# One run of 71 expert blocks in the first layer of a two-layer mixture kernel, with ScalarE scaling the picked results

## The chip, the cores and the metric

The kernel runs on one core of a Trainium2 chip. The metric is the device time of one execution in microseconds (us). The kernel before took 704.65 us (median of 3 runs, 702.89 to 705.10). "PE" is TensorE, "DVE" VectorE, "ACT" ScalarE, "POOL" GpSimd and "SP" SyncE, whose queue starts most DMAs.

## The reference, cut to what matters

`x` holds 8 sequences of 512 tokens of 128 channels: 4096 tokens, 32 tiles of 128. Two layers follow each other; each adds to `x` an attention-like part and a mixture of 8 experts, both computed from the layer-normed `x`.

```
xn = layernorm(x)                                    # layer 1
x  = x + linear_attention(xn) + ffn0(xn)
xn = layernorm(x)                                    # layer 2
x  = x + minGRU_2_layers(xn) + ffn1(xn)

ffn0: topw, sel = top_k(softmax(xn @ gate_w.T), 2); weights normed to 1
      out = sum over the 2 picks of w * down[e]( up[e](xn) * gelu(gate[e](xn)) )   # 128 -> 2 x 512 -> 128
ffn1: 2 picks by cosine similarity, weights by softmax of the 2 scores
      out = sum over the 2 picks of w * ( gelu(xn @ W1[e] + b1[e]) @ W2[e] + b2[e] )  # 128 -> 512 -> 128
```

Linear attention keeps running sums of key x value products along each sequence. The minGRU is a gated recurrence along each sequence, two layers deep. Everything is fp32, except the 0/1 matrices that build the lists.

## The kernel before, in words

**Blocks and slots.** Only the two picked experts of a token are computed. The 4096 tokens are handled in two halves of 16 tiles. For each half and layer DVE chooses the picks (`picks`), gives each of the 4096 picks a place sorted by expert, each expert's share rounded up to 128 rows (`places`), and writes one-hot factors (`build_list`) that PE multiplies into a table: block by block, which 128 tokens it works on (`list_chunk`, read back by `read_list`). `experts` computes which expert each block has. A half has 39 blocks (32 if all were full, and 7 for the rounding), so there are four stages `s` = 0 to 3 (layer 1 halves 0 and 1, layer 2 halves 0 and 1) of `NB` = 39 blocks, 156 in all.

**A slot.** The program is written by hand as slots `n` = 0 to 155, one block each, and every engine has its own list in program order. For slot n SP loads the expert's weights (`load_weights`, 4 slots ahead); POOL fetches the tokens' rows by an indirect DMA 7 slots ahead (`fetch`) and puts the result of slot n-1 by another (`put_result`); PE transposes the block of slot n+2 (`load_xpose`), does `gate` and in layer 1 `up`, and `down` of an earlier block (1 behind in layer 1, 2 behind in layer 2); ACT copies the transposed block (`evict_x`), does `gelu` and copies the result (`evict_y`); DVE multiplies gate and up (`product`, layer 1) or adds the inner bias (`inner_bias`, layer 2). In layer 2 the chain of a block is gate (PE), bias (DVE), gelu (ACT), down (PE).

**Side work** rides in these slots at fixed numbers:

- Attention: slots 14 to about 50 (`attention_step(n - LAG)`).
- The boundary between the layers (`boundary`, times in the table `AT`): the half's results are loaded back, `add_results` adds them to `x` weighted by the pick weights, then statistics, normalising (3 of 4 tiles by DVE, 1 by ACT), router, list for the next stage. The boundary of half 0 rides in stage 1, that of half 1 in stage 2. The weights are applied by DVE: `scalar_tensor_tensor`, x = result * weight + x, 8 instructions of 128x128 a group, 4 groups a half. Stage 2's results are added in stage 3 at its slots 5, 6, 8, 9 (`RESULTS_ADD_AT`), the last stage's at the very end, where ACT scales the second pick.
- The recurrence: 8 units a half, one in every second slot from `GRU_FROM` (66 and 113). A unit is two 512-column matmuls, four ACT instructions (`gru_update` and `gru_value` one slot later, `gru_keep` and `gru_raise` two slots later) and on DVE `gru_step` three slots later.

A stage ends with a small break: PE finishes the last `down`, then transposes and gates the first blocks of the next one, whose fetches need the new list.

## Time and profile before

| | |
|---|---|
| median of 3 runs | 704.65 us (702.89 to 705.10) |
| the profiled execution: its own time / its span | 703.85 us / 702.1 us |
| PE busy | 608.5 us (87%) |
| DVE busy | 506.4 us (72%) |
| ACT busy | 282.6 us (40%) |
| POOL busy | 389.2 us (55%) |
| mean granted TensorE clock | 0.956 |
| chain that ended last | PE 52%, DVE 30%, issue 8%, DMA 3%, ACT 3%, POOL 2% |

How to read it: the profiled execution's span runs from its first to its last instruction, and 1.75 us of its own time lie around it. A slot's place in time is read from its `product` (L1634) or `inner_bias` (L1639) on DVE: slot 0 at 63.1 us, slot 78 (the first of layer 2) at 444.6 us, slot 155 at 680.1 us. The busy share is a mean over phases with different limits, so single stretches are looked at below.

### The profile page before, as it was taken

What the parts mean: (1) busy time and instruction counts of PE and PEld (TensorE: products, weight loads), DVE (VectorE), ACT (ScalarE), POOL (GpSimd) and SP (SyncE); (2) the same over time, 40 slices, a digit from 0 to 9 for tenths busy, and PEclk for the clock granted to TensorE, in tenths of its full rate; (3) what the DMA queues carried; (4) which work ended last, traced back from release to release, by engine and by line L of the source; (5) the groups of instructions that cost most, each with busy time, mean ns of one, the idle gap of its engine ahead of it and who ended that gap; (6) DMA issues with size and microseconds to landing.
All of it is one profiled execution on the core that took longest, in us unless ns stands there. A gap on an engine that the chain in (4) does not pass through costs nothing.

```text
span 702.1 us, 14898 instructions
## 1 busy us (share of the span) xinstructions
PE 608.5 (87%) x4251; PEld 517.6 (74%) x4251; DVE 506.4 (72%) x1232; ACT 282.6 (40%) x712; POOL 389.2 (55%) x375
## 2 busy tenths in 40 slices
PE   1968989899899998997999998879988889889980
PEld 0756768788788886887999877668977766779870
DVE  5873698799988799998846895678568627853324
ACT  3442544422222223422365543433632446544433
POOL 5414344776566575644555535347756564567761
PEclk9968999999999999999999999999999989999996
DMA  7507443444344344444786623534644337365525
GB/s 207 210 27 252 141 127 114 147 117 121 106 116 121 125 121 151 165 127 129 270 295 198 182 76 112 166 128 151 205 126 123 98 117 238 91 189 171 163 64 187
DMA packets 51308, 104.82 MB, mean 149 GB/s; under 512 B 9464, under 2 KB 18976, under 8 KB 51104
## 3 DMA queue, kind: packets, MB, share of 16 engines
q1 hardware_dynamic: 39312, 82.39, 37.8%
q0 software_dynamic: 9984, 20.47, 9.6%
q10 hardware_dynamic: 1936, 1.01, 0.6%
q8 instruction: 40, 0.66, 0.4%
q14 instruction: 36, 0.29, 0.1%
HBM read 87.32 MB, written 16.52 MB: 148 GB/s over the span
## 4 chain that ended last, share of the span: by engine, by line
PE 52%; DVE 30%; issue 8%; DMA 3%; ACT 3%; POOL 2%; DVEq 1%; SPq 0%; POOLq 0%; ACTq 0%
PE ps L781 14%; PE ps L804 12%; PE ps L788 7%; PE ps L645 5%; PE ps L763 3%; DVE scr L1419 2%; DVE scr L1428 2%; PE ps L849 2%; DVE x L1540 2%; DMA fsc<-sorted_tokens,tokens 2%; DVE fsc L1639 2%; PE ps L850 2%; DVE fsc L1634 2%; DVE big L1322 1%; POOL fsc L524 1%
## 5 line engine op out<-in xcount | busy, mean ns | idle before, releaser
L531 POOL DMA_INDIRECT results<-fsc,rows x156 | 162.5, 1042 | 214.5 <-ACT fsc L1018 196.9
L524 POOL DMA_INDIRECT fsc<-sorted_tokens,tokens x156 | 158.0, 1013 | 67.1 <-issue 42.2
L781 PE MATMUL ps<-fsc,wsb 128*128 128x128 f32 x1248 | 174.3, 284 | 0.1
L781 PEld LDWEIGHTS ps<-fsc,wsb 128*128 128x128 f32 x1248 | 157.0, 197 | 8.4 <-issue 5.4
L1639 DVE TENSOR_TENSOR fsc<-ps,b1T 128x512 f32<-128x512 f32 x78 | 53.7, 688 | 92.2 <-PE ps L781 86.5
L804 PE MATMUL ps<-big,fsc 128*128 x624 | 88.3, 286 | 14.1 <-ACT fsc L1028 8.4
L1028 ACT ACTIVATE fsc<-fsc 128x512 f32<-128x512 f32 x78 | 49.2, 630 | 123.0 <-DVE fsc L1639 121.5
L804 PEld LDWEIGHTS ps<-big,fsc 128*128 128x128 f32 x624 | 78.2, 196 | 19.6 <-issue 19.4
L788 PE MATMUL ps<-fsc,wsb 128*128 128x128 f32 x624 | 86.4, 283 | 3.8 <-DVE fsc L1634 3.6
L1634 DVE TENSOR_TENSOR fsc<-ps,fsc 128x512 f32<-128x512 f32 x78 | 53.7, 688 | 49.3 <-PE ps L788 43.8
L804 PE MATMUL ps<-dw,fsc 128*128 x624 | 83.7, 277 | 3.8 <-ACT fsc L1010 3.3
L1010 ACT ACTIVATE fsc<-ps 128x128 f32<-128x128 f32 x156 | 42.8, 274 | 100.2 <-PE ps L763 99.9
L788 PEld LDWEIGHTS ps<-fsc,wsb 128*128 128x128 f32 x624 | 79.2, 199 | 5.2 <-DVE fsc L1634 5.1
L1018 ACT ACTIVATE fsc<-ps 128x128 f32<-128x128 f32 x156 | 42.0, 269 | 96.3 <-PE ps L804 96.2
L804 PEld LDWEIGHTS ps<-dw,fsc 128*128 128x128 f32 x624 | 76.7, 194 | 4.8 <-issue 4.8
L645 PE MATMUL ps<-scr,tri 128*128 128x512 f32 (+1 forms) x192 | 67.4, 487 | 2.8 <-DVE scr L1419 2.8
L1024 ACT ACTIVATE fsc<-ps 128x512 f32<-128x512 f32 x78 | 46.6, 597 | 47.0 <-PE ps L781 46.3
L645 PEld LDWEIGHTS ps<-scr,tri 128*128 128x128 f32 x192 | 34.1, 190 | 33.9 <-issue 33.9
L763 PE MATMUL ps<-ident,fsc 128*128 128x128 f32 x156 | 45.4, 291 | 14.0 <-ACT fsc L1018 3.5
L333 POOL TENSOR_TENSOR scr<-big 128x1152 f32<-128x1152 f32 x22 | 49.4, 2244 | 3.6 <-PE ps L645 3.0
L1419 DVE TENSOR_TENSOR scr<-ps,big 128x1152 f32<-128x1152 f32 x32 | 43.3, 1353 | 10.1 <-PE ps L645 9.9
L1428 DVE TENSOR_REDUCE scr<-scr 128x144 f32<-128x1152 f32 x32 | 43.0, 1345 | 0.3
(233 smaller groups left out, 792.9 us busy)
## 6 DMA issues: line engine op xcount, KB each, us to landing
wsb<-in_gu SPq DMA_DIRECT2D x78, 512.0 KB, 3.7
wsb<-in_w SPq DMA_DIRECT2D x78, 256.0 KB, 2.9
big<-results SPq DMA_DIRECT2D x24, 256.0 KB, 4.9
sorted_tokens<-xn SPq DMA_DIRECT2D x16, 256.0 KB, 2.0
fsc<-sorted_tokens,tokens POOLq DMA_INDIRECT x156
results<-fsc,rows POOLq DMA_INDIRECT x156
x<-in_x SPq DMA_DIRECT2D x4, 512.0 KB, 8.0
dw<-in_dw SPq DMA_DIRECT2D x1, 2048.0 KB, 7.9
```

Of the source, the lines that this page charges most:

```text
L333: return engine.tensor_tensor(out=kvx[t % 3].rearrange("p (h f e) -> p h f e", h=H, f=HV), in0=heads(value_cols(t), HV).unsqueeze(3).to_br ...
L524: pool.indirect_dma_start(xg[n % NXG], None, stores[s % 2], bass.IndirectOffsetOnAxis(ap=tokens[s % 2][:, b:b + 1].bitcast(u32), axis=0))\
L531: pool.indirect_dma_start(res_d, bass.IndirectOffsetOnAxis(ap=rows[n // NB % 2][:, n % NB:n % NB + 1].bitcast(u32), axis=0), yb[n % NYB], ...
L645: ins = mm(tri_out[:, k:k + w], tri[:], kvx[t % 3][:, k:k + w], start=True, stop=True)
L763: xpose(bank[X_BANK][:, cols(n % NXT)], xg[n % NXG][:, 0:D], ident[:]).then_inc(xgT_psum, 1)
L781: ins = mm(bank[at][:, cols(fc)], ws[n % NWS][:, cols(fc)], xgT[n % NXT], start=True, stop=True)
L788: ins = mm(bank[U_BANK][:, cols(fc)], ws[n % NWS][:, cols(FC + fc)], xgT[n % NXT], start=True, stop=True)
L804: ins = mm(y_at(n), hT[n % NHT][:, cols(fc)], wb[:, bass.ds(e * FC * D + fc * D, D)], start=(fc == 0), stop=(fc == FC - 1))
L1419: v.tensor_tensor(out=pr.rearrange("p (h f e) -> p h f e", h=H, f=HV), in0=tri_out.rearrange("p (h f e) -> p h f e", h=H, f=HV), in1=heads ...
L1428: c.add(v.tensor_reduce(out=red[g % 2][:, j * H * HV:(j + 1) * H * HV], in_=heads(pr), axis=AX.X, op=ALU.add))
L1634: v.tensor_tensor(out=hT[n % NHT], in0=bank[U_BANK], in1=fa[n % 2], op=ALU.mult).then_inc(hT_ready, 1)
L1639: v.tensor_tensor(out=fa[n % 2].rearrange("p (c t) -> p c t", c=FC), in0=bank[(G_BANK, U_BANK)[n % 2]].rearrange("p (c t) -> p c t", c=FC) ...
```

## The change

**One run of 71 slots in layer 1.** Stages 0 and 1 become one run of `N0` = `NBLK` = 71 slots. Half 0's list covers slots 0 to 39: slots 0 to 24 can only be full blocks of one expert, then come 8 "mixed" blocks, one per expert, which half 0 fills with what is left over after its full blocks. Half 1's list covers slots 25 to 70: it fills up the mixed blocks and then has its own. Results of half 0 are complete after slot 39, and its boundary rides from slot 40 on, in 31 slots where it had 39; its steps are drawn together accordingly (`AT[1]`: list read at its slot 28 instead of 34). Layer 2 keeps two stages of 39. The attention stays at the same slot numbers; the recurrence starts at slots 66 and 106. The program has 149 slots.

**Pick weights by ScalarE.** At every boundary, in the last stage too, ACT now multiplies the loaded results by the weights in place (`scale_results`, 8 instructions a group, at the end of its slot), and DVE's `add_results` waits for that (`scaled`) and adds two 128x512 tensors.

**Smaller parts.** Half of the one-hot factors of layer 2's first list (chunks 2 and 3) are made by ACT (`ACT_HOT[2]` = 2) at boundary slot 24. DVE normalises 2 of 4 tiles, ACT 2. `places` and `experts` have more steps in layer 1.

```diff
-N0 = 2 * NB
+N0 = NBLK
+MIXED, MIX_END = HT * 2 - E + 1, HT * 2 + E
+FIRST = (0, MIXED, N0, N0 + NB)
+WIDTH = (MIX_END, N0 - MIXED, NB, NB)
+STAGES = {0: (0, N0), 2: (N0, NB), 3: (N0 + NB, NB)}
-ACT_HOT = 3
+MINE = 2
+NEXT_FETCH = {3: (0,), 2: (1, 2, 3), 1: (4, 5, 6)}
+ACT_HOT = (3, CHUNKS, 2, CHUNKS)
-      1: dict(add=(5, 7, 9, 10), ... scaled=22, pace=7, ranks=25, gap=25, ranked=26, build=28, chunks=(30, 31, 32, 33), listed=34),
+      1: dict(add=(4, 5, 7, 8), ... scaled=19, pace=8, ranks=22, gap=22, ranked=23, build=24, building={25: 2, 26: 2, 27: 4},
+              chunks=(26, 27, 28, 28), experts=26, listed=28),
-GRU_FROM = (NB + 27, 3 * NB - 4)
+GRU_FROM = (N0 - 5, N0 + NB - 4)
...
 # ACT
+                for k in range(HG):
+                    if b == at["add"][k]:
+                        scale_results(a, k)
...
+                if b == at["build"]:
+                    for k in range(ACT_HOT[s + 1], CHUNKS):
+                        one_hot(s + 1, k)
...
+            def scale_results(s, k):
+                act.wait_ge(wgt_ready, s + 1)
+                if s < NS - 1:
+                    act.wait_ge(y_in[k], 32 * (s + 1))
+                else:
+                    act.wait_ge(y_last[k], 32)
+                for p in range(2 if s < NS - 1 else 1):
+                    to = result(s * HG + k, 1 - p)
+                    for j in range(TPS):
+                        at = (1 - p) * HT + k * TPS + j
+                        ins = fn(to[:, j * D:(j + 1) * D], to[:, j * D:(j + 1) * D], ACT.Identity, scale=wgt[s % 2][:, at:at + 1])
+                ins.then_inc(scaled, 1)
...
+                    if s == NS - 1 and b in RESULTS_ADD_AT:
+                        scale_results(NS - 2, RESULTS_ADD_AT.index(b))
...
 # DVE, add_results
-                for p in range(2 if s < NS - 1 else 1):
+                dve.wait_ge(scaled, r + 1)
+                c.wait()
+                xk = group(x, g)
+                if s < NS - 1:
+                    c.link(v.tensor_tensor(out=xk, in0=xk, in1=group(result(r, 0), 0), op=ALU.add))
+                else:
+                    for j in range(TPS):
+                        c.add(v.scalar_tensor_tensor(... as before, first pick ...))
                     c.wait()
-                    for j in range(TPS):
-                        xt = x[:, (g * TPS + j) * D:(g * TPS + j + 1) * D]
-                        at = p * HT + k * TPS + j
-                        ins = v.scalar_tensor_tensor(out=xt, in0=result(r, p)[:, j * D:(j + 1) * D], scalar=wgt[s % 2][:, at:at + 1],
-                                                     in1=xt, op0=ALU.mult, op1=ALU.add)
...
+                v.tensor_tensor(out=xk, in0=xk, in1=group(result(r, 1), 0), op=ALU.add).then_inc(y_added, 1)
```

Two places show what moves. First DVE in the second stage of layer 2, at that stage's slots 5 and 6, before (`fsc<-ps,b1T` is the inner bias, `x<-big,wgt,x` the weighted add, `scr` the recurrence):

```order
L1639 TENSOR_TENSOR fsc<-ps,b1T 128x512
L1540 SCALAR_TENSOR_TENSOR x<-big,wgt,x 128x128 x8
L1649 SCALAR_TENSOR_TENSOR scr<-ps,bzh,scr 128x512
L1652 SCALAR_TENSOR_TENSOR scr<-scr 128x512
L1657 SCALAR_TENSOR_TENSOR scr<-scr 128x512
```

and now:

```order
L1763 TENSOR_TENSOR fsc<-ps,b1T 128x512
L1665 TENSOR_TENSOR x<-x,big 128x512
L1672 TENSOR_TENSOR x<-x,big 128x512
L1773 SCALAR_TENSOR_TENSOR scr<-ps,bzh,scr 128x512
L1776 SCALAR_TENSOR_TENSOR scr<-scr 128x512
L1781 SCALAR_TENSOR_TENSOR scr<-scr 128x512
```

The eight weighted adds have become two plain ones, at the same place behind the bias. ACT in the same slot and the next, now (`fsc<-fsc` is the gelu, `big<-big,wgt` the scaling, `fsc<-ps` the copies of blocks and results):

```order
L1157 ACTIVATE scr<-ps 128x128
L1129 ACTIVATE big<-big,wgt 128x128 x8
L1062 ACTIVATE fsc<-ps 128x128
L1080 ACTIVATE fsc<-fsc 128x512
L1147 ACTIVATE scr<-scr,bzh 128x512
L1070 ACTIVATE fsc<-ps 128x128
L1152 ACTIVATE scr<-scr,ones 128x512
L1129 ACTIVATE big<-big,wgt 128x128 x8
```

The scaling stands behind the slot's gelu, its recurrence instructions and its result copy. Second, ACT at slots 64 and 65, where the one-hots of chunks 2 and 3 come in; before:

```order
L1024 ACTIVATE fsc<-ps 128x512
L1018 ACTIVATE fsc<-ps 128x128
L1000 ACTIVATE xnT<-xnT,ln 128x128 x2
L1010 ACTIVATE fsc<-ps 128x128
L1024 ACTIVATE fsc<-ps 128x512
```

and now:

```order
L1076 ACTIVATE fsc<-ps 128x512
L1070 ACTIVATE fsc<-ps 128x128
L1052 ACTIVATE xnT<-xnT,ln 128x128 x2
L997 ACTIVATE big<-lane,dst_low 128x128 x8
L1001 ACTIVATE big<-big,ones 128x1024
L997 ACTIVATE big<-lane,dst_low 128x128 x8
L1001 ACTIVATE big<-big,ones 128x1024
L1062 ACTIVATE fsc<-ps 128x128
L1076 ACTIVATE fsc<-ps 128x512
```

Eighteen instructions stand between slot 64's work and slot 65's gelu (the last row).

## Rows read from the trace of the kernel before

**Rows 1.** the windows view: three stretches; busy us per engine, granted clock, DMA share, GB/s

```profile
420.00:430.00 10.00, 7.53 (x40) 6.06 (x39) 5.77 (x14) 2.87 (x6) 5.04 (x6) 0.83 0.39 118
...
560.00:580.00 20.00, 16.12 (x87) 12.33 (x86) 6.67 (x9) 9.70 (x23) 12.34 (x13) 0.83 0.43 131
...
640.00:682.00 42.00, 38.96 (x304) 35.53 (x303) 12.45 (x18) 17.48 (x53) 30.93 (x33) 1.00 0.44 133
```

**Rows 2.** timeline (start, duration, engine, line): DVE, two slots between attention and boundary

```profile
343.77 0.69 DVE L1634 TENSOR_TENSOR fsc<-ps,fsc 128x512 f32<-128x512 f32 x1 [0.39 <-PE ps L788]
...
346.56 0.69 DVE L1634 TENSOR_TENSOR fsc<-ps,fsc 128x512 f32<-128x512 f32 x1 [0.97 <-PE ps L788]
```

**Rows 3.** timeline, PE: gate of slot 64

```profile
378.78 1.06 PE L781 MATMUL ps<-fsc,wsb 128*128 128x128 f32 x8
```

**Rows 4.** timeline, DVE: slot 64, then slots 78, 83, 88, 92, 122 and 127

```profile
381.07 0.84 DVE L1634 TENSOR_TENSOR fsc<-ps,fsc 128x512 f32<-128x512 f32 x1
...
444.56 0.69 DVE L1639 TENSOR_TENSOR fsc<-ps,b1T 128x512 f32<-128x512 f32 x1 [1.89 <-PE ps L781]
...
462.50 0.69 DVE L1639 TENSOR_TENSOR fsc<-ps,b1T 128x512 f32<-128x512 f32 x1 [2.64 <-PE ps L781]
...
481.14 0.68 DVE L1639 TENSOR_TENSOR fsc<-ps,b1T 128x512 f32<-128x512 f32 x1
...
490.92 0.69 DVE L1639 TENSOR_TENSOR fsc<-ps,b1T 128x512 f32<-128x512 f32 x1 [0.71 <-issue]
...
589.93 0.69 DVE L1639 TENSOR_TENSOR fsc<-ps,b1T 128x512 f32<-128x512 f32 x1 [2.67 <-PE ps L781]
...
610.63 0.67 DVE L1639 TENSOR_TENSOR fsc<-ps,b1T 128x512 f32<-128x512 f32 x1
```

**Rows 5.** timeline, ACT: one-hots of one chunk at the start, and what follows

```profile
38.92 2.43 ACT L960 ACTIVATE scr<-lane,dst_low 128x128 bf16<-128x128 bf16 x8
...
42.44 1.13 ACT L934 ACTIVATE xn<-big 128x512 f32<-128x512 f32 x2
```

**Rows 6.** timeline, DVE: slot 126, bias, weighted add, recurrence step

```profile
605.16 0.68 DVE L1639 TENSOR_TENSOR fsc<-ps,b1T 128x512 f32<-128x512 f32 x1
...
605.76 2.31 DVE L1540 SCALAR_TENSOR_TENSOR x<-big,wgt,x 128x128 f32<-128x128 f32 x8
...
607.98 0.75 DVE L1649 SCALAR_TENSOR_TENSOR scr<-ps,bzh,scr 128x512 f32<-128x512 f32 x1
```

**Rows 7.** timeline, ACT: slot 126, gelu, and the next slot's first

```profile
605.88 0.63 ACT L1028 ACTIVATE fsc<-fsc 128x512 f32<-128x512 f32 x1 [0.64 <-DVE fsc L1639]
...
607.72 0.28 ACT L1010 ACTIVATE fsc<-ps 128x128 f32<-128x128 f32 x1
```

**Rows 8.** timeline, ACT: the first group at the very end

```profile
691.85 1.28 ACT L1133 ACTIVATE wsb<-wsb,wgt 128x128 f32<-128x128 f32 x4 [6.88 <-DMA wsb<-results]
```

**Rows 9.** timeline, DVE: the same group, and its second add

```profile
691.92 1.14 DVE L1540 SCALAR_TENSOR_TENSOR x<-wsb,wgt,x 128x128 f32<-128x128 f32 x4 [11.14 <-DMA wsb<-results]
...
693.16 0.69 DVE L1547 TENSOR_TENSOR x<-x,wsb 128x512 f32<-128x512 f32 x1
```

**Rows 10.** timeline, PE: a recurrence unit, and what follows

```profile
432.70 1.02 PE L849 MATMUL ps<-xnT,wz 128*128 128x512 f32 x2
...
434.42 1.02 PE L864 MATMUL ps<-big,scr 128*128 128x512 f32 x2
```

**Rows 11.** timeline, PE: break between stages 0 and 1, and down of slot 77

```profile
268.56 1.15 PE L804 MATMUL ps<-dw,fsc 128*128 x8
...
271.74 1.12 PE L781 MATMUL ps<-fsc,wsb 128*128 128x128 f32 x8
...
439.54 1.15 PE L804 MATMUL ps<-dw,fsc 128*128 x8 [0.53 <-issue]
```

**Rows 12.** timeline, DVE: list places at the start, wide steps

```profile
33.98 0.29 DVE L1263 TENSOR_TENSOR scr<-scr 128x128 f32<-128x128 f32 x1
...
34.30 0.29 DVE L1264 TENSOR_TENSOR scr<-scr 128x128 f32<-128x128 f32 x1
```

More of the change, by code:

```diff
@@ new lines @@
+ADD_BETA_AT = (4, 5, 6, 12, N0 + 4, N0 + 7, N0 + 7, N0 + 10)
+AT = {0: dict(scaled=-1, pace=6, ranks=2, gap=3, ranked=3, build=6, building={7: 2, 8: 2, 9: 2, 10: 2}, chunks=(8, 9, 10, 11), experts=11, listed=12),
+      1: dict(add=(4, 5, 7, 8), moments=(6, 9), scales=(10, 11, 12), mine=(13, 13, 14, 14), theirs=(13, 13, 14, 14), store=(15, 16, 16, 17),
+              xT=(14, 14, 15, 15), xT_evict=(15, 15, 16, 16), proj=(15, 16, 17, 18), proj_evict=(16, 17, 18, 19),
+              squares=(16, 17, 18, 19), scaled=19, pace=8, ranks=22, gap=22, ranked=23, build=24, building={25: 2, 26: 2, 27: 4},
+              chunks=(26, 27, 28, 28), experts=26, listed=28),
@@ L335, in outer, with hots_before, table, blocks_of @@
                                         in1=heads(key_cols(t)).unsqueeze(2).to_broadcast([P, H, HV, HE]), op=ALU.mult)
+        def hots_before(s):
+            return sum(CHUNKS - ACT_HOT[k] for k in range(s))
+        def table(n):
+            s = sum(n >= first for first in FIRST) - 1
+            return s, n - FIRST[s]
+        def blocks_of(s, a):
+            return a[:, reads[s]:reads[s] + WIDTH[s]]
         def bias_wait(engine, u):
@@ L557, in _ @@
                         put_result(n - 1)
+                    if s < NS - 1:
+                        for k in NEXT_FETCH.get(count - b, ()):
+                            fetch(first + count + k)
+                put_result(first + count - 1)
         @block.tensor
@@ L891, in _ @@
             ffn(0)
-            ffn(1)
             pe.wait_ge(w2_in, 16 * E)
@@ L938, in gap, with one_hot @@
                 fn(rs[5][:], rs[4][:], ACT.Tanh, scale=0.5).then_inc(gap_tanh, 1)
+            def one_hot(s, k):
+                hot, pick = one_hots(s)
+                act.wait_ge(low_ready, s + 1)
+                for i in range(k * PIECE, (k + 1) * PIECE):
+                    ins = fn(hot[:, i * P:(i + 1) * P], lane[:], ACT.Abs, bias=low[:, i:i + 1], scale=-1.0)
+                ins.then_inc(hot_far, 1)
+                mine = hot[:, k * PIECE * P:(k + 1) * PIECE * P]
+                act.wait_ge(hot_far, k - ACT_HOT[s] + 1 + hots_before(s))
+                fn(mine, mine, ACT.Relu, bias=ones[:, 0:1], scale=-1.0).then_inc(hot_built, 1)
             root(0, 0)
@@ L1698, in ffn @@
                     recurrence(n)
[L1699 to L1705 removed]
+                    if s >= 2 and b + 1 < count:
+                        e = load_expert(n + 1)
+            routing = {s: (picks(s), places(s), build_list(s)) for s in range(1, NS)}
+            for s in STAGES:
+                ffn(s)
             for k in range(HG):
```

431 lines of the change are left out of this document (242 added, 189 removed).

## The prediction

> **What bounds the kernel now.** I read the page's busy shares first, then the windows, then the timelines of PE, DVE and ACT at the places that the change touches. PE has the largest share, but the reader should look stretch by stretch. In quiet layer 1 slots PE alone sets the pace: one `product` follows the other after 2.79 us, and DVE is idle for part of it [rows 2]. Where side work rides along, DVE's list is as long as PE's. There a rule of the program matters: DVE's first instruction of a layer 2 slot, the bias, is what the block's gelu and `down` and PE's gate two slots later wait for. So in a layer 2 slot with much DVE work a slot lasts as long as DVE's own list, waits included. In slot 126 the bias starts at 605.16, the weighted add follows at 605.76, the recurrence step at 607.98 [rows 6], and the next bias at 610.63 [rows 4], with no idle time.
>
> **The slots that go.** Seven layer 1 slots go. At PE's 2.79 us [rows 2] they are worth 19.5 us if nothing else changes. All of them go between slot 64 and the start of layer 2, since work before slot 64 keeps its slot number. I therefore walk that stretch. Before, from the gate of slot 64 at 378.78 [rows 3] to layer 2's first bias at 444.56 [rows 4] it took 65.8 us. Now:
>
> - Slot 64. DVE's `product` comes 1.9 us after the gate, then some ten dependent list steps until the factors for the one-hots are known; the wide ones take 0.32 us each [rows 12], which bounds them at 3.2, and I take 2.8 more after the product's 0.6: ACT can start at 5.4. One chunk of one-hots on ACT takes from 38.92 to 42.44, 3.5 us [rows 5]; two take 7.0. ACT is held until 12.4, and slot 65's gelu, behind it in ACT's list, ends at 13.3. PE has done slot 65's matmuls at 5.7 and then has nothing: some 7.5 us idle.
> - Slots 66 to 70: five times 2.8, three recurrence units of 1.7 (432.70 to 434.42 [rows 10]), four list chunks together 1.2, and 1.9 in which PE waits for DVE's list steps and `experts`: 22.3.
> - The break to layer 2: as before, from the last `down` at 439.54 [rows 11] to the bias at 444.56, 5.0.
> - Half clock after the idle time: 1.7. The stretch from 420 to 430 shows a mean clock of 0.83 [rows 1], that is 3.4 us at 1.2 instead of 2.4 GHz, work for 1.7 us lost.
>
> Sum 13.3 + 22.3 + 5.0 + 1.7 = 42.3. The stretch is 23.5 us shorter, in spite of the held gelu. Bounds: 16 (the new list comes late for the first fetches, another 5 to 7) to 32 (the one-hots hidden).
>
> **The added wait.** This decides the sign. `add_results` on DVE now waits until ACT has scaled the results in the same slot. ACT's list in that slot is: gelu, which itself waits for this slot's bias on DVE; two recurrence instructions and the result copy; then the eight scalings. So ACT cannot be ahead of DVE: it can begin only when DVE has done the bias and already stands at the wait. In slot 126 the bias starts at 605.16, gelu at 605.88, and ACT is through its slot at 607.72 [rows 6, 7]: 2.56 after the bias began. Four scalings of this shape took 1.28 at the end of the kernel [rows 8], 0.39 for one and 0.3 for each further one: eight take 2.5. The scaled results are there 5.1 us after the bias began, and DVE, free after 0.6, has waited 4.5. Two 128x512 adds then take 1.3 (the bias, a tensor op of that size, is followed after 0.60; the second ends at 0.69). A call costs DVE 5.8 instead of 2.22 (605.76 to 607.98 [rows 6]): 3.6 more, eight times in layer 2. Queued behind the waiting instruction are the recurrence step and the next bias, hence the next gelu, `down` and PE's gates.
>
> - Stage 3, its slots 5 to 9: before 20.7 us (589.93 to 610.63 [rows 4]), DVE working nearly all of it. Now four calls at 3.6 more, less 0.2 of idle time: +14.2.
> - Stage 2, its slots 0 to 13: before 46.4 (444.56 to 490.92), where the recurrence had mostly ended before the adds. Now five more slots of the recurrence fall here. DVE's list: slots 0 to 4: five biases of 0.6, three steps of 2.65, nine 128x512 adds or products of 0.6, 16.4. Slots 5 to 9: biases 3.0, four calls 23.2, two steps 5.3, four more 512-wide instructions 2.4, 33.9 (before 18.6, 462.50 to 481.14). Slots 10 to 13: before 9.8, now two more steps and two 512-wide instructions, 6.5, less 1.1 idle, 15.2. Sum 65.5: +19.1.
>
> Bounds of a call: -0.9 (1.3 for 2.22, no wait) to +3.9 (a list slot with all of ACT's work).
>
> In layer 1 the same wait costs little. At slots 44, 45, 47 and 48 DVE has 3 to 4 us of attention between `product` and the wait at two of them, and PE is the slower engine there again a few slots later. Against DVE's 2.2 to 1.3 I take -1.0 for the four together (-4 to +3).
>
> **The smaller terms.** The break between stages 0 and 1 goes: `down` at 268.56 lasts 0.9 in its group, the next gate starts at 271.74 [rows 11], 2.3 of which 0.4 are transposes that stay: -1.9. At the start, `places` has three more wide steps (0.32 [rows 12], partly paired) and five small ones, all before the first fetch: +1.3 (0.8 to 2.0). Slots 3 to 12, where DVE's list is full: the same steps, wider tables, together +1.9 (0 to 5); the much larger `experts` there falls while ACT is busy with exponentials. Normalising by ACT: 0, ACT has room at that place. At the very end: DVE's four weighted adds ran beside ACT's scaling (691.92 beside 691.85 [rows 8, 9]) and now start after it: one time 1.28, +1.3; later groups follow at DVE's pace.
>
> **Sum.** -23.5 + 19.1 + 14.2 - 1.9 - 1.0 + 1.3 + 1.9 + 1.3 = +11.4. On the profiled execution's own 703.85 us (span 702.1 and 1.75 around it) that is 715.3. The median of the runs is 0.8 above that execution, so it stands at 716.1 on the median. I predict 716.
>
> **Two rules weighed.** Rows 6 show DVE without a gap in the add slots, and ACT free most of the time. The Trainium skill, "Perfetto Trace Analysis", Optimizing Scalar/DVE Operations, says that if DVE is saturated, moving some of its work to Scalar may make sense. By that rule every call is a gain, and the sum would be that of the first rival. The rule says nothing of who waits for the moved work; rows 6 and 7 show that here the same slot's DVE does.
>
> After the break to stage 3 the stretch 560 to 580 has a mean clock of 0.83 [rows 1], behind gaps on PE, so idle stretches cost clock in this kernel. The Trainium skill, "TensorE: Matmul & The Clock Gate", What's actually happening, says the same: the array falls to half rate when idle and only activity releases it. By that rule the new waits cost more than themselves, which is the third rival.
>
> **The rivals.**
>
> 1. The change does what its layout suggests: DVE is relieved and the wait costs nothing, because ACT's scaling is done before DVE comes to it. For it: ACT busy only 17.5 of the 42 us from 640 to 682 [rows 1]. Against it: ACT's list puts the scaling behind the same slot's gelu. The eight waits of 4.5 go, 36 us: 716 - 36 = 680. Chance 0.10.
> 2. The waits stand but are half swallowed: PE catches up its own side work in them, and it was the slower engine at the first and last slot of each group (idle 2.6 and 2.7 on DVE before slots 83 and 122 [rows 4]). Two to three of the eight waits, 9 to 14 us, and perhaps 3 of the held gelu: about 702. Chance 0.14; half of it is below 701.7, a tenth within 0.3%.
> 3. Slower still: PE's half clock after each of the eight waits, 1.7 each where PE then sets the pace, half of the cases, +7; or the first fetches of layer 2, whose list is now read 2 slots ahead of the break instead of 4, arrive late, +6. About 724. Chance 0.14.
>
> My forecast, DVE's list through ACT as the pace in the add slots, has 0.62, own range 707 to 722.
>
> **How the numbers follow.** About 0.3% is what a measurement of this kernel tells from no change (702.5 to 706.8 us). Faster: rival 1 and more than half of rival 2, with 0.02 for an error in the seven slots' worth: 0.20. Same: 0.06, from rival 2 and the forecast's lower end. Slower: 0.74. The range for 8 in 10 reaches from 700 to 726: it leaves out rival 1 and the tails.
>
> **What would show it.** Right: in stages 2 and 3 four idle times of DVE of 4 to 5 us each before the first plain add, ended by ACT's scaling; layer 2's stage 3 slots 5 to 9 lasting about 35 us; from the gate of slot 64 to layer 2's first bias about 42 us with one PE idle time of 7 to 8 us ended by a gelu; the gap after slot 39 gone. Wrong: DVE reaching the adds with `scaled` already signalled, or PE without idle time in those slots. If the add slots of layer 2 last less than 28 us in each stage, the forecast fails there; if the stretch before layer 2 is not 20 us shorter, it fails in the walk.

## The result, and the profile after

The changed kernel took 734.1 us (median of 4 executions, 731.0 to 734.29) against 703.81 us for the kernel before on the same chip: ratio 1.042, 95% interval 1.038 to 1.045. Slower, as forecast, but by 27 to 30 us instead of 11 to 12, and outside the range of 700 to 726. The profiled execution took 731.0 us with a span of 729.3, 27.2 above the span of before; all differences below are between spans of profiled executions unless a median is named.

The table gives the time from one start of VectorE's first slot instruction (`product` or `inner_bias`) to another. "L2a" and "L2b" are layer 2's stages, with their own slot numbers. e1, e3, e4, e5, e7 and e13 are experiments, told below; e4, e7 and e13 are built on the kernel before.

```
stretch (us)        before   after     e1     e3     e5  |   e4     e7    e13
start to slot 0      63.1     63.0   63.6   63.9   64.8  |  64.0   63.4   63.4
slots 0-13           68.8     76.0   75.8   75.4   75.8  |  69.5   68.6   68.6
slots 14-63         249.2    247.3  248.7  247.4  248.8  | 245.5  251.0  250.9
slot 64 to L2a       63.5     37.0   37.6   38.0   35.6  |  63.9   50.5   49.1
L2a slots 0-4        17.9     16.8   16.8   16.8   16.8  |  17.9   15.5   16.8
L2a slots 5-9        18.6     35.8   21.0   20.9   21.0  |  27.8   20.9   20.9
L2a slots 10-13       9.8     21.3   21.9   24.0   20.9  |  11.2   16.9   21.0
L2a 14 to L2b 4      99.0    101.3  102.1  101.3   99.4  |  99.1   98.9   98.9
L2b slots 5-9        20.7     36.1   20.7   23.8   20.7  |  36.1   20.7   20.7
the rest             91.5     94.8   90.9   92.1   91.6  |  95.4   92.5   93.0
span                702.1    729.3  698.9  703.6  695.4  | 730.3  698.9  703.2
```

The timeline of after (start, duration, engine, line), VectorE's first instruction of slots 64, 71, 76, 81, 85, 115 and 120, which answers to [rows 4]:

```profile
386.24 0.69 DVE L1758 TENSOR_TENSOR fsc<-ps,fsc 128x512 f32<-128x512 f32 x1
...
423.25 0.69 DVE L1763 TENSOR_TENSOR fsc<-ps,b1T 128x512 f32<-128x512 f32 x1 [5.21 <-PE ps L834]
...
440.04 0.69 DVE L1763 TENSOR_TENSOR fsc<-ps,b1T 128x512 f32<-128x512 f32 x1
...
475.82 0.68 DVE L1763 TENSOR_TENSOR fsc<-ps,b1T 128x512 f32<-128x512 f32 x1
...
497.11 0.69 DVE L1763 TENSOR_TENSOR fsc<-ps,b1T 128x512 f32<-128x512 f32 x1 [3.22 <-PE ps L834]
...
598.43 0.69 DVE L1763 TENSOR_TENSOR fsc<-ps,b1T 128x512 f32<-128x512 f32 x1 [2.63 <-PE ps L834]
...
634.53 0.69 DVE L1763 TENSOR_TENSOR fsc<-ps,b1T 128x512 f32<-128x512 f32 x1
```

Before layer 2 the change gained: 63.5 us became 37.0 (a part of this is work that moved into layer 2, see e7). The loss is behind it: L2a's first 14 slots 27.5 us, L2b's slots 5 to 9 15.4 us, and 7.2 us in slots 0 to 13.

**The add slots.** Timeline of after, L2b slot 6 to the bias of slot 7: VectorE and ScalarE mixed, in order of time. It answers to [rows 6, 7].

```profile
607.81 0.67 DVE L1763 TENSOR_TENSOR fsc<-ps,b1T 128x512 f32<-128x512 f32 x1
...
608.50 0.63 ACT L1080 ACTIVATE fsc<-fsc 128x512 f32<-128x512 f32 x1 [4.75 <-DVE fsc L1763]
...
610.42 2.44 ACT L1129 ACTIVATE big<-big,wgt 128x128 f32<-128x128 f32 x8
...
613.09 0.69 DVE L1665 TENSOR_TENSOR x<-x,big 128x512 f32<-128x512 f32 x1 [4.61 <-ACT big L1129]
...
613.81 0.69 DVE L1672 TENSOR_TENSOR x<-x,big 128x512 f32<-128x512 f32 x1
...
614.63 0.69 DVE L1763 TENSOR_TENSOR fsc<-ps,b1T 128x512 f32<-128x512 f32 x1
```

VectorE finishes the bias, stands 4.61 us, and ScalarE, which could start its gelu only after that bias, idled 4.75 us before it: each waits for the other in turn. The waits view of after counts these idles (VectorE, what it waited for: us, times, longest). Eight of them, 4.5 to 4.7 us each, are those of the eight calls in layer 2; the ninth, 1.9 us, lies in the first boundary:

```profile
DVE x L1665 <- ACT big L1129: 38.7, 9, 4.7
```

The windows view of after (columns: length, busy us of PE, its weight load, DVE, ACT, POOL, granted clock, DMA share, GB/s) for L2a slots 5 to 9 and 10 to 13 and L2b slots 5 to 9:

```profile
440.00:476.00 36.00, 23.92 (x125) 17.25 (x123) 16.56 (x25) 20.06 (x57) 10.68 (x11) 0.81 0.22 66
476.00:497.00 21.00, 14.15 (x73) 11.47 (x74) 14.23 (x44) 6.44 (x16) 8.16 (x8) 0.76 0.21 62
598.00:635.00 37.00, 22.49 (x125) 16.55 (x124) 17.52 (x24) 20.26 (x59) 12.10 (x12) 0.83 0.23 69
```

Here no engine is busy for much over two thirds. The granted clock of 0.81 over 36 us means 14 us at 1.2 instead of 2.4 GHz. Engines that wait in turns show like this here: every engine's share falls in the same stretch.

**L2a slots 10 to 13.** Timeline of after, VectorE and PE from the end of slot 10 to the bias of slot 12 (`L1781` is the recurrence's scan, `L917` and `L919` PE's matmuls and transposes that use it, `L834` the gate):

```profile
480.33 1.22 DVE L1781 TENSOR_TENSOR_SCAN scr<-scr 128x512 f32<-128x512 f32 x1
...
481.61 2.08 PE L917 MATMUL ps<-big,scr 128*128 128x512 f32 x2 [2.03 <-DVE scr L1781]
483.47 1.91 PE L919 MATMUL ps<-ident,scr 128*128 128x128 f32 x8
...
485.39 1.19 PE L834 MATMUL ps<-fsc,wsb 128*128 128x128 f32 x8
...
486.73 0.69 DVE L1763 TENSOR_TENSOR fsc<-ps,b1T 128x512 f32<-128x512 f32 x1 [3.04 <-PE ps L834]
```

The profile puts PE's wait of 2.03 us down to VectorE's scan; then its recurrence matmuls stand ahead of the next gate, and VectorE's bias of slot 12 waits 3.04 us for that gate: here too the engines work in turns. `L917` took 2.08 us, where the same pair of matmuls before took 1.02 [rows 10], as at 1.2 instead of 2.4 GHz.

**Slots 64 and 65.** Timeline of after, ScalarE's one-hots and what follows on the three engines:

```profile
389.73 2.44 ACT L997 ACTIVATE big<-lane,dst_low 128x128 bf16<-128x128 bf16 x8 [2.44 <-DVE dst_low L1431]
...
395.72 1.15 ACT L1001 ACTIVATE big<-big,ones 128x1024 bf16<-128x1024 bf16 x1
...
396.78 0.26 ACT L1062 ACTIVATE fsc<-ps 128x128 f32<-128x128 f32 x1
396.93 0.59 ACT L1076 ACTIVATE fsc<-ps 128x512 f32<-128x512 f32 x1
...
397.13 0.45 PE L813 MATMUL ps<-ident,fsc 128*128 128x128 f32 x1 [8.10 <-issue]
...
397.61 0.69 DVE L1758 TENSOR_TENSOR fsc<-ps,fsc 128x512 f32<-128x512 f32 x1 [7.17 <-ACT fsc L1076]
```

PE idles 8.10 us. The profile names only "issue". In the program PE's next transpose (`load_xpose`) waits for ScalarE's copy of a transposed block (L1062, through at 397.04), and that copy, like the gelu (L1076) right behind it, stands behind 18 one-hot instructions. Forecast: 7.5 us, ended by the gelu.

**Slot 12.** Timeline of after, VectorE and GpSimd:

```profile
122.64 2.18 POOL L354 TENSOR_TENSOR scr<-big 128x1152 f32<-128x1152 f32 x1
...
123.07 2.92 DVE L1388 TENSOR_TENSOR scr<-block_at,ends 1x1104 f32<-1x1104 f32 x1
...
127.86 2.72 DVE L1394 TENSOR_SCALAR scr<-block_at,rest_at 1x46 f32<-1x46 f32 x1
128.34 2.18 POOL L354 TENSOR_TENSOR scr<-big 128x1152 f32<-128x1152 f32 x1
...
131.23 0.69 DVE L1758 TENSOR_TENSOR fsc<-ps,fsc 128x512 f32<-128x512 f32 x1
```

The block's `product` starts 9.75 us after that of slot 11, where it was 3.10 before. VectorE is not idle: it works on `experts`, and two of its instructions last far longer than they do in e8, below. The 46-element one ends 0.06 us after GpSimd's outer product (128.34 + 2.18).

**The end.** ScalarE's last scalings and VectorE's weighted add now follow each other, which answers to [rows 8, 9]:

```profile
717.22 1.28 ACT L1129 ACTIVATE wsb<-wsb,wgt 128x128 f32<-128x128 f32 x4 [5.86 <-DMA wsb<-results]
...
718.73 1.14 DVE L1669 SCALAR_TENSOR_TENSOR x<-wsb,wgt,x 128x128 f32<-128x128 f32 x4 [11.57 <-ACT wsb L1129]
```

### The profile page after: what moved, and what is told of

Same layout as the page of the kernel before. It is cut to its first block and busy times, and to the rows that moved or that the text cites. A ratio compares the mean times of both kernels' runs of the same rounds, so it can differ in the third digit from the quotient of the medians.

```text
span 729.3 us, 14441 instructions
## 1 busy us (share of the span) xinstructions
PE 598.0 (82%) x4076; PEld 500.6 (69%) x4076; DVE 490.4 (67%) x1151; ACT 312.0 (43%) x813; POOL 374.4 (51%) x363
## 5 line engine op out<-in xcount | busy, mean ns | idle before, releaser
L582 POOL DMA_INDIRECT results<-fsc,rows x149 | 153.6, 1031 | 256.9 <-ACT fsc L1070 241.5
L574 POOL DMA_INDIRECT fsc<-sorted_tokens,tokens x149 | 150.9, 1013 | 66.6 <-issue 42.7
L834 PE MATMUL ps<-fsc,wsb 128*128 128x128 f32 x1192 | 164.2, 282 | 0.3 <-issue 0.2
L834 PEld LDWEIGHTS ps<-fsc,wsb 128*128 128x128 f32 x1192 | 148.8, 196 | 9.6 <-issue 6.7
L857 PE MATMUL ps<-big,fsc 128*128 x624 | 88.9, 287 | 21.9 <-ACT fsc L1080 16.2
L841 PE MATMUL ps<-fsc,wsb 128*128 128x128 f32 x568 | 77.1, 279 | 10.9 <-DVE fsc L1758 10.9
L1062 ACT ACTIVATE fsc<-ps 128x128 f32<-128x128 f32 x149 | 40.6, 272 | 97.5 <-PE ps L813 97.3
L1758 DVE TENSOR_TENSOR fsc<-ps,fsc 128x512 f32<-128x512 f32 x71 | 49.0, 690 | 45.0 <-PE ps L841 36.1
L841 PEld LDWEIGHTS ps<-fsc,wsb 128*128 128x128 f32 x568 | 70.4, 195 | 12.2 <-DVE fsc L1758 12.2
L857 PE MATMUL ps<-dw,fsc 128*128 x568 | 76.3, 278 | 2.6 <-ACT fsc L1062 2.6
L1070 ACT ACTIVATE fsc<-ps 128x128 f32<-128x128 f32 x149 | 40.0, 269 | 89.2 <-PE ps L857 89.2
L857 PEld LDWEIGHTS ps<-dw,fsc 128*128 128x128 f32 x568 | 70.0, 194 | 3.7 <-issue 3.6
L1076 ACT ACTIVATE fsc<-ps 128x512 f32<-128x512 f32 x71 | 42.3, 596 | 35.3 <-PE ps L834 34.7
L1545 DVE TENSOR_TENSOR scr<-ps,big 128x1152 f32<-128x1152 f32 x32 | 43.3, 1354 | 11.6 <-PE ps L695 11.3
L813 PEld LDWEIGHTS ps<-ident,fsc 128*128 128x128 f32 x149 | 21.7, 145 | 35.5 <-issue 25.7
```

The lines of the kernel that those rows point to most:

```text
L574: pool.indirect_dma_start(xg[n % NXG], None, sources[s], bass.IndirectOffsetOnAxis(ap=tokens[s % 2][:, b:b + 1].bitcast(u32), axis=0))\
L582: pool.indirect_dma_start(res_d, bass.IndirectOffsetOnAxis(ap=rows[s % 2][:, b:b + 1].bitcast(u32), axis=0), yb[n % NYB], None).then_inc(y ...
L813: xpose(bank[X_BANK][:, cols(n % NXT)], xg[n % NXG][:, 0:D], ident[:]).then_inc(xgT_psum, 1)
L834: ins = mm(bank[at][:, cols(fc)], ws[n % NWS][:, cols(fc)], xgT[n % NXT], start=True, stop=True)
L841: ins = mm(bank[U_BANK][:, cols(fc)], ws[n % NWS][:, cols(FC + fc)], xgT[n % NXT], start=True, stop=True)
L857: ins = mm(y_at(n), hT[n % NHT][:, cols(fc)], wb[:, bass.ds(e * FC * D + fc * D, D)], start=(fc == 0), stop=(fc == FC - 1))
```

## The experiments

Ratios are to the kernel before on the same chip, with 95% intervals.

**e1: additions back on VectorE.**

```diff
 # ACT
             def scale_results(s, k):
+                if s < NS - 1:
+                    return
 # DVE: add_results as in the kernel before
```

> The changed kernel with one part undone: the weighted additions of the first three boundaries are made by VectorE again, as before; the run of 71 slots, its lists and the one-hots on ScalarE stay. Theory (VectorE's wait of 4.5 to 4.7 us in each call of add_results, and the slots that it stretches, make the loss): slots 5 to 9 of stage 3 fall from 36.1 to about 21 us, those of stage 2 from 35.8 to about 24, slots 10 to 13 of stage 2 from 21.3 to about 17; the whole falls by 25 to 32 us, to 702 to 709 us, near the kernel before. Rival (the recurrence of the first half, which now runs beside the second boundary, is what stretches stage 2): only stage 3 comes back, 15 us, and the whole is 716 to 721 us. Second rival (the wait is swallowed by something that stays): less than 8 us, 726 us or more.

Measured: 700.95 us, ratio 0.997 (0.994 to 0.999), just below the 702 to 709 expected; span 698.9. Both add stretches came back (35.8 to 21.0, 36.1 to 20.7), which is 30.2 of the 30.4 us that the span fell: the scaling on ScalarE, with its wait, cost more than the whole loss of 27.2. L2a slots 10 to 13 did not come back (21.9), against that part of the expectation. The windows of e1, the same three stretches:

```profile
442.00:463.00 21.00, 17.63 (x109) 13.26 (x108) 19.53 (x48) 11.01 (x25) 10.28 (x11) 1.00 0.33 99
463.00:484.00 21.00, 15.35 (x86) 13.23 (x85) 14.82 (x45) 6.45 (x16) 9.17 (x10) 0.78 0.26 78
587.00:608.00 21.00, 18.54 (x123) 14.73 (x121) 20.11 (x47) 10.93 (x26) 13.34 (x12) 1.00 0.39 108
```

In the first and the third VectorE is busy 19.5 and 20.1 of 21 us, and the clock is full. The second looks like after's: neither engine full, clock 0.78.

**e2: one-hots back on VectorE.**

```diff
-ACT_HOT = (3, CHUNKS, 2, CHUNKS)
+ACT_HOT = (3, CHUNKS, CHUNKS, CHUNKS)
```

> The changed kernel with the second list's one-hots back on VectorE, nothing else. Theory (the gelu of slot 65 stands behind the two one-hot pieces in ScalarE's order and TensorE idles 8 us there): that idle goes, VectorE gets 16 one-hot instructions of about 0.17 us more, 2.8 us, in slots whose end is not VectorE's; the stretch from slot 64 to the first bias of layer 2 falls from 37.0 to about 31 us and the whole by 4 to 6 us, to 728 to 730 us. Rival (something else is late in those slots, so that the stall only changes its name): 0 to 2 us, 732 to 734 us.

Measured: 730.85 us, ratio 1.039 (1.035 to 1.043). The step from slot 64 to 65 fell from 11.4 to 4.1 us, the stretch from 37.0 to 32.8: of a step 7.2 us longer 4.3 us were lost over the stretch, the rest came back in the slots behind. The whole fell less than the 4 to 6 us expected: 2.0 us between the spans, 3.3 between the medians (ratio 1.042 to 1.039, with intervals that overlap).

**e3: the plain additions one slot later.** ScalarE's work stays, only where VectorE waits for it changes. (Two of the bias additions also get a wait that keeps their order behind the moved additions.)

```diff
+                if g in (HG + 1, HG + 3):
+                    dve.wait_ge(y_added, g + 1)
...
-                    if b == at["add"][k]:
+                    if b == at["add"][k] + 1:
                         add_results(a, k)
...
-                    if s == NS - 1 and b in RESULTS_ADD_AT:
+                    if s == NS - 1 and b - 1 in RESULTS_ADD_AT:
...
```

> The changed kernel with VectorE's plain additions of the first three boundaries one slot later than ScalarE's scaling of the same group; the scaling itself (2.4 us a call on ScalarE) stays where it is, so only the wait in the same slot is taken away. Theory (the wait is the price, not ScalarE's work): the idles of 4.5 to 4.7 us ahead of the first plain addition go, VectorE has 1.4 us a call instead of 2.2 before the change, and the whole falls by 26 to 34 us, to 700 to 708 us, no later than with the additions back on VectorE. Rival (ScalarE's 2.4 us stand in the gelu's way, whoever waits): slots 5 to 9 of stages 2 and 3 keep more than half of their 29 us, and the whole stays above 717 us.

Measured: 708.08 us, ratio 1.007 (1.004 to 1.010), span 703.6. 25.7 of the 27.2 us are gone with ScalarE doing as much as before. So it was the place of the wait that cost, not the work. The waits view of e3: where after has nine waits of 38.7 us together, six of 10.2 us are left, 3.7 us at most.

```profile
DVE x L1667 <- ACT big L1129: 10.2, 6, 3.7
```

Its span is still 4.7 us above e1's, though ScalarE does VectorE's multiplications, and its median lies at the upper end of the 700 to 708 us expected; "no later than with the additions back on VectorE" did not hold. The difference lies where four of the six waits, 8.0 us, are left: L2a slots 10 to 13 (24.0 against 21.9) and L2b slots 5 to 9 (23.8 against 20.7).

**e4: the kernel before with the scaling alone** (the same `scale_results` and plain additions at its own slots).

> The kernel before with ScalarE's scaling and VectorE's plain additions alone, at its own slots; no mixed blocks, no run of 71. Theory (twelve calls with the wait, eight of them beside gelu and one-slot chains of the last two stages, cost what the whole change lost and the relief of the run of 71 was real): 24 to 32 us more than before, 728 to 736 us, most of it in slots 5 to 9 of stages 2 and 3. Rival (the price comes from meeting the recurrence, which in the kernel before is done before the second boundary): 12 to 17 us, 716 to 721 us.

Measured: 729.87 us, ratio 1.036 (1.031 to 1.041), +28.2 in the span. The one part makes a loss as large as the whole change's by itself. L2b 5 to 9 shows 36.1 us again; L2a 5 to 9 shows 27.8, less than after's 35.8. In this kernel the recurrence has mostly ended before these additions, ScalarE has none of its instructions ahead of the scaling, and the four waits are 3.39 us each. And slots 44 to 50, the first boundary's, fell from 33.5 to 29.6 us: there the scaling is a gain.

**e5: e1 and e2 together, the run of 71 alone.**

> The changed kernel with both the weighted additions and the second list's one-hots back on VectorE: the run of 71 slots alone. Theory (the two prices are separate): the stretch from slot 64 to layer 2's first bias falls by 4.2 us, as it did when the one-hots alone went back, and the whole to 696 to 698 us from 701. Rival (the price of the one-hots was part of the waits of the additions): 700 to 702 us.

Measured: 697.41 us, ratio 0.991 (0.988 to 0.994). As expected (696 to 698). The change without the scaling of the first three boundaries and the one-hots on ScalarE is a gain of 0.9%. The stretch before layer 2 gave 1.9, not 4.2 us; the rest of the 3.5 us lies elsewhere.

**e6: `experts` one slot later** (on e5).

```diff
-AT = {0: dict(... experts=11, listed=12),
+AT = {0: dict(... experts=12, listed=12),
```

> As the run with both parts back, and the expert numbers of the second list (eight VectorE instructions, 1104 comparisons) computed in slot 12 instead of slot 11, behind the product of slot 12. There ScalarE has its exponentials ahead of the gelu of slot 13, so VectorE is idle for several us. Theory (they hold the product of slot 12, for which ScalarE and TensorE are ready): the gap of 9.8 to 10.1 us ahead of slot 12 shrinks to 3 to 4.5 us, slot 13 grows from 2.9 to 6 to 7.5 us, slots 12 and 13 together fall by 2.5 to 4 us and so does the whole, to 693 to 695 us. Rival (the gap moves to slot 13 whole, since ScalarE's exponentials and VectorE's waits do not lie side by side there): less than 1 us.

Measured: 693.83 us, ratio 0.987 (0.983 to 0.991). Slot 12 takes 3.1 us, slot 13 8.5 instead of 6 to 7.5, together only 1.3 us less where 2.5 to 4 were expected. Slots 0 to 13 together took 72.6 instead of 75.8, and the whole fell by 3.6 us, inside the 2.5 to 4 expected, though not in the two slots alone.

**e8: GpSimd kept away** (on e5).

```diff
             after(engine, tri_psum, t - 2)
+            if t < 2:
+                engine.wait_ge(blocks_ready, 2)
```

> As the run with both parts back, but GpSimd's first two outer products wait until VectorE has the second list's expert numbers; VectorE's program is untouched. In the changed kernel the comparison of 1104 elements takes 2.92 us from 123.07, while GpSimd's outer product runs from 122.64 to 124.82, and an instruction of 46 elements takes 2.72 us and ends at 130.58, with the second outer product from 128.34 to 130.52. Theory (the two engines exclude each other on something while such a pair runs): the comparison takes about 1.2 us and all others of those with 46 elements about 0.2 us; the gap ahead of slot 12 falls from 10.1 to 5.5 to 6.5 us, though slot 13 grows by about as much less 3 us. Rival (these durations are VectorE's own, from the broadcast operands or from ScalarE's late signal): they stay at 2.9 and 2.7 us.

Measured: 692.54 us, ratio 0.985 (0.981 to 0.990); slot 12 takes 5.6, slot 13 4.3, slots 0 to 13 71.3 us. The same instructions in e8:

```profile
123.75 1.28 DVE L1392 TENSOR_TENSOR scr<-block_at,ends 1x1104 f32<-1x1104 f32 x1
...
126.89 0.23 DVE L1398 TENSOR_SCALAR scr<-block_at,rest_at 1x46 f32<-1x46 f32 x1
```

2.92 became 1.28 and 2.72 became 0.23 with VectorE's program untouched, as expected. GpSimd held VectorE, and slots 0 to 13 are 4.5 us shorter without it. The Trainium skill, "SBUF — State Buffer", SBUF: two separate sides, says that VectorE and GpSimd share a port pair which one of them locks for a whole instruction while the other is fully blocked, on VectorE's side only with two SBUF inputs or in a 2-port mode. The comparison of 1104 elements, with two SBUF inputs, agrees in both traces (2.92 and 1.28 us). The page also says that the one that starts first gets the pair; by the records of after the 46-element instruction began 0.48 us before GpSimd's product and was still the one held (the profile's times for GpSimd are rough), so that part is not borne out here.

**e7 and e13: what else L2a lost.** The kernel before with the recurrence begun 5 slots ahead of layer 2 (e7), and with the attention and bias additions of groups 4 to 7 at the changed kernel's places as well (e13).

```diff
 # e7
-GRU_FROM = (NB + 27, 3 * NB - 4)
+GRU_FROM = (2 * NB - 5, 3 * NB - 4)
 # e13, besides
-ADD_ATTENTION_AT = (... NB + 31, NB + 33, NB + 35, NB + 37)
+ADD_ATTENTION_AT = (... N0, N0 + 1, N0 + 2, N0 + 3)
-ADD_BETA_AT = (4, 5, 6, 12, 2 * NB, 2 * NB + 1, 2 * NB + 2, 2 * NB + 3)
+ADD_BETA_AT = (4, 5, 6, 12, N0 + 4, N0 + 7, N0 + 7, N0 + 10)
```

> The kernel before with the first half's recurrence begun 5 slots ahead of layer 2 instead of 12, as far ahead as in the changed kernel; nothing else. Theory (the recurrence, where it meets the additions and norm sums of the second boundary, costs by itself what stage 2 of the changed kernel lost beside the waits): slots 10 to 13 of stage 2 grow from 9.8 to 20 to 22 us, slots 5 to 9 from 18.6 to about 21 us, and slots 64 to 77 fall by 10 to 14 us, since seven of the recurrence's slots leave them; the whole is between 2 us less and 5 us more than before. Rival (it comes from the mixed blocks' order, not from the meeting): slots 10 to 13 stay below 13 us.

> The kernel before with the recurrence begun 5 slots ahead of layer 2, and the attention and the output bias of groups 4 to 7 added in layer 2's slots 0 to 10, both where the changed kernel has them. With the late recurrence alone, layer 2's first 14 slots took 55.4 us against 46.4 before and 58.7 to 59.6 in the changed kernel without its waits. Theory (these additions are the rest, since VectorE is the engine that is busy there): 58 to 60 us, and the whole 1 to 4 us above the run with the late recurrence alone, 701 to 704 us. Rival (the rest comes from the mixed blocks): 55 to 56.5 us.

Measured: e7 700.23 us (0.994, 0.993 to 0.996), 4.4 us below before and so outside the expectation (2 us less to 5 us more). L2a's slots 5 to 9 took the 20.9 us expected, but slots 10 to 13 16.9 instead of 20 to 22, and the first 14 slots together 53.3 us; the 55.4 that the expectation of e13 names for them is a misreading. e13 704.29 us (1.000, 0.998 to 1.003), the 14 slots 58.6 us, and each of its three parts within 0.1 us of e5, so the mixed blocks have no part in it. Of the 12.3 us that e5 loses there against before, the recurrence makes 6.9 and the eight attention additions with the four bias additions 5.3. Slots 64 to 77 gave 13.0 in e7 for it and 14.4 in e13: moving the recurrence alone is a small gain, moving all of it is even, and what the run of 71 seems to win before layer 2 contains it.

Slots 10 to 13 are 4.1 us longer in e13 than in e7, though VectorE has only one more 128x512 addition in them (0.7 us). The windows of e7 and of e13 for these slots:

```profile
470.00:487.00 17.00, 12.17 (x91) 10.50 (x91) 13.86 (x44) 6.33 (x16) 8.79 (x9) 1.00 0.34 98
...
470.00:491.00 21.00, 15.36 (x90) 13.00 (x90) 14.44 (x45) 6.44 (x16) 9.11 (x9) 0.84 0.28 82
```

The rest goes with the granted clock: 0.84 over 21 us is 6.7 us at 1.2 GHz, work for 3.4 us lost, by estimate. Why the clock fell in e13 and not in e7, with 1.00 in both in slots 5 to 9, stays open.

**e9 to e12, e14, e15: combinations.** All on e6. e9: with e8's wait. e10: e9 with ScalarE's scaling in the first boundary alone. e11: e9 with the attention of groups 4 to 7 in slots 68 to 70. e12: all of it. e14: e12 without e8's wait. e15: e14 without the attention moved.

```diff
 # e10, e12, e14, e15 (on VectorE's side add_results likewise)
-                if s < NS - 1:
+                if 0 < s < NS - 1:
                     return
...
 # e11, e12, e14
-ADD_ATTENTION_AT = (LAG + 26, LAG + 27, LAG + 29, LAG + 30, N0, N0 + 1, N0 + 2, N0 + 3)
+ADD_ATTENTION_AT = (LAG + 26, LAG + 27, LAG + 29, LAG + 30, N0 - 3, N0 - 3, N0 - 2, N0 - 2)
```

> Both parts back on VectorE, the second list's expert numbers in slot 12, and GpSimd's first two outer products waiting for them. Theory (moving the numbers and keeping the outer products out of their way save different things): slot 12 takes 3.1 us as with the move alone, slot 13 6.3 us as in the kernel before instead of 8.5, and the whole falls by 1 to 2.5 us below the better of the two, to 690 to 692.5 us. Rival (ScalarE's exponentials cover what the outer products held): 692.5 to 694 us.

> The run before this one in the list, with ScalarE's scaling and VectorE's plain additions in the first boundary alone (its additions lie in slots 44, 45, 47 and 48 of the run of 71); the other two boundaries keep VectorE's weighted additions. There VectorE was busy for 34.1 of 36 us with its own weighted additions and 32.1 with the scaling on ScalarE. Theory (where VectorE is the engine that everything waits for and ScalarE has its results early, ScalarE's scaling is a gain): slots 44 to 50 take 31.0 instead of 32.5 us, and the whole 1 to 2 us less. Rival (the wait is a price there too and only the order hid it): no difference, within 0.5 us, or more time.

> The first run of this list, with the attention of groups 4 to 7 added in slots 68 to 70 instead of slots 71 to 74. VectorE is busy 4.4 to 4.9 of every 5 us from 420 to 465 us (slots 71 to 81), and 0.6 and 0.3 of 5 us at 405 to 410 and 415 to 420 (slots 68 and 70). Theory (in the first half of stage 2 VectorE is the bound, by the recurrence, the additions and the attention together): eight instructions, 5.5 us of VectorE, leave slots 71 to 75, which fall from 16.8 to 12 to 15 us, while slots 64 to 70 stay within 1.5 us; the whole falls by 2 to 4 us. Rival (TensorE's order or the recurrence's chain is the bound there): slots 71 to 75 fall by less than 0.7 us or give it back in slots 64 to 70.

> All of these together: the run of 71, the one-hots and the additions of the second and third boundary on VectorE, ScalarE's scaling in the first boundary alone, the expert numbers in slot 12, the first two outer products behind them, the attention of groups 4 to 7 in slots 68 to 70. Theory (they lie in different stretches and add up): 3 to 6 us below the first run of this list, 685 to 689 us, 16 to 19 us faster than the kernel before. Rival (what one gives another takes back, by half clock or by VectorE being late at the next place): 689 us or more.

> The combination of all, with GpSimd's outer products free to start as in the changed kernel: the expert numbers in slot 12, the first boundary scaled by ScalarE, the attention of groups 4 to 7 in slots 68 to 70. Theory (delaying the outer products shifted GpSimd against VectorE in the slots behind, which cost up to 6.6 us in slots 14 to 35): slots 14 to 35 take 125 to 126 us, the whole is 688 to 692 us. Rival (those slots vary by themselves, from run to run of one kernel): a spread of 5 us and more over the executions, with a median of 693 us or more.

> The same without the attention moved. Theory (the gain of ScalarE's scaling in the first boundary is 1.4 us and that of the attention moved is 0 to 2 us): 690 to 694 us, 0 to 2 us above the run with the attention moved. Rival (the attention in slots 68 to 70 costs more there than it gives in layer 2): as fast or faster than that run.

```
        median (executions)       ratio (interval)        slots 14-35  44-50  L2a 0-13
e6      693.83 (692.2-700.1)   0.987 (0.983-0.991)      125.6    32.4   58.7
e8      692.54 (691.3-697.5)   0.985 (0.981-0.990)      123.5    32.4   58.7
e9      699.87 (693.2-702.8)   0.993 (0.990-0.996)      132.2    32.5   58.6
e10     697.45 (691.7-698.9)   0.990 (0.986-0.993)      131.6    31.1   59.6
e11     700.27 (693.8-705.9)   0.995 (0.992-0.998)      131.5    32.2   56.1
e12     695.22 (692.9-700.1)   0.989 (0.986-0.993)      126.5    31.7   57.6
e14     693.97 (690.6-695.3)   0.987 (0.984-0.989)      126.4    31.1   57.8
e15     693.12 (690.6-695.5)   0.985 (0.982-0.988)      124.7    31.1   58.2
```

(e6 and e8 ran on one chip, e9 to e12 on a second, e14 and e15 on a third; the ratios compare them better than the medians.) One local expectation held: ScalarE's scaling in the first boundary gives 1.4 us in slots 44 to 50 (e10 beside e9). The attention moved shortens L2a slots 0 to 4 from 16.8 to 15.4 us, less than the 12 to 15 expected. The sums did not hold: e9 was slower than e6, by 6 us in the medians and some 4 by the ratios, and not 1 to 2.5 faster; slot 13 stayed at 8.4 us; e11 was no faster than e9; e12 and e14 missed their 685 to 689 and 688 to 692 us; of these sums only e15's, 690 to 694, held. In e9's profiled execution, its slowest, GpSimd met VectorE elsewhere. Timeline of e9, slots 20 and 21, GpSimd's two outer products and four VectorE instructions:

```profile
171.16 3.54 DVE L356 TENSOR_TENSOR scr<-big 128x1152 f32<-128x1152 f32 x1
...
171.29 2.18 POOL L356 TENSOR_TENSOR scr<-big 128x1152 f32<-128x1152 f32 x1
...
178.41 0.14 DVE L1245 TENSOR_TENSOR simn<-simn 8x1 f32<-8x1 f32 x1
...
178.47 2.17 POOL L356 TENSOR_TENSOR scr<-big 128x1152 f32<-128x1152 f32 x1 [1.61 <-PE ps L697]
178.59 2.06 DVE L1246 SCALAR_TENSOR_TENSOR simn<-simn 8x1 f32<-8x1 f32 x1
...
180.88 0.67 DVE L1765 TENSOR_TENSOR fsc<-ps,fsc 128x512 f32<-128x512 f32 x1
```

An instruction on 8 numbers lasts 2.06 us, until GpSimd is through; at its two other places in this trace it takes 0.15. The slot took 10.3 us, in e6 6.3. The executions of e10 and e11 have the same 10.3 us; those of e8 and e12, with the same wait on GpSimd, have 6.3. So that e8's wait caused the longer slot is argued, not shown. e9's own nine executions spread over 9.6 us, which fits pairs that meet in some of them only; with one traced execution of each kernel this too is not shown. So the differences of 1 to 2 us among these eight are not shown by their medians. What is shown is that e6, e8, e14 and e15 beat the kernel before, by 1.3 to 1.5%; after, at its ratio of 1.042, is 5.6 to 5.8% slower than they are.

## Why the prediction was right in sign and wrong in size

The sum was +11.4; +27.2 was measured. Term by term, forecast and measured:

- **The added wait, the mechanism: right, and its price too.** Forecast: idles of 4.5 us, 3.6 us more a call, eight calls, 28.8 us; measured idles of 4.6, and 29.6 us between after and e1 in the stretches with these eight calls (14.8 + 15.4, less 0.6 given back in L2a 10 to 13), 30.4 in the spans. The sign was right for this reason and not by luck. L2b slots 5 to 9: +14.2 forecast, +15.4 measured. Rivals 1 and 2 (waits free or half swallowed) fell. The rule on moving work that the prediction cites (the Trainium skill, "Perfetto Trace Analysis", Optimizing Scalar/DVE Operations) paid in this kernel only where the moved work was ready: -1.4 us in the first boundary, where one of four calls still waited, 1.9 us (e10); +15.4 in L2b.
- **The seven slots: -23.5 forecast, -26.5 measured**, with the idle time behind the one-hots as forecast (7.5 forecast, 8.1 measured); the one-hots on ScalarE made the stretch 4.3 us longer (e2). Taken as the prediction took it, from the gate of slot 64 (383.37 in after), it is 39.9 us against 65.8, -25.9. In that walk `product` was put 1.9 us behind the gate; the rows give 2.3.
- **L2a slots 0 to 13: +19.1 forecast, +27.5 measured. This is the step that failed most.** The waits in it were right (14.4 forecast, 14.2 between after and e1), and slots 0 to 4 took 16.8 us for 16.4, slots 5 to 9 35.8 for 33.9. What failed was "slots 10 to 13 ... two more steps and two 512-wide instructions, 6.5, less 1.1 idle, 15.2": 21.3 measured. The list was summed well, VectorE was busy 14.2 us of it. The premise failed that "a slot lasts as long as DVE's own list, waits included": PE's recurrence matmuls wait for the scan, which stands near the end of VectorE's list of one slot, and stand themselves ahead of the gate that VectorE needs for the bias after the next. So the slot behind a scan is as long as PE's part, and VectorE waits (3.04 us ahead of the bias of slot 12, 3.22 ahead of that of slot 14). At full clock this costs little: with the recurrence alone moved these slots take 16.9 us (e7). With the attention and bias additions moved as well they take 21.0 (e13), at a granted clock of 0.84 instead of 1.00; in after it is 0.76. The sum had no term for the clock in layer 2.
- **Slots 3 to 12: +1.9 forecast, +7.2 measured in slots 0 to 13.** The prediction set the larger `experts` under ScalarE's exponentials. It stood one slot ahead of them, and GpSimd held VectorE there: with GpSimd kept away slots 0 to 13 took 4.5 us less (e8).
- **The smaller ones:** start +1.3 (measured -0.1), slots 14 to 63, the break and the first boundary's additions together, -2.9 (-1.9), L2b's end and the tail +1.3 (+3.3), the stretch between the two add zones 0 (+2.3; 0.4 in e5).

The misses are +8.4, +5.3, -3.0, +1.2, -1.4, +1.0, +2.0 and +2.3: 15.8 us. Rival 3 (half clock behind the waits, 724) was nearest in time, and its sign shows: the granted clock of the two add stretches was 0.81 and 0.83, in e1 1.00 in both. But the waits' price came out within 1 us without a charge for the clock; how much of it is clock stays open. Its other half, late first fetches, does not show: L2a's slots 0 to 4 took 16.8 us. Open too is what sets which GpSimd instruction meets VectorE in an execution.

## What to carry to other kernels

Before work is moved to an idle engine, ask in which order that engine reaches it, and what it itself waits for in that slot. If that is the engine being relieved, the two take turns and both lose; taking the result one slot later removed 25.7 us here, and leaving the work where it was removed 30.4. A slot's length is the sum of one engine's list only as long as no other engine waits for something in the middle of that list. And look at every instruction that lasts longer than its size: a hold by another engine shows as duration, not as idle time.
